# Graph network, one core: out-degrees from the finished counts, fewer and larger units of the build, more complement counts in attention, the last attention block tile by tile

### What is the reference?

```python
h = x                                                # layer 0, degrees clipped at 1
for _ in range(10):
    agg = segment_sum((h * deg_out[:, None] ** -0.5)[src], dst)
    h = 0.9 * agg * deg_in[:, None] ** -0.5 + 0.1 * x
x = layernorm(x + h)
agg = segment_sum(x[src] + edge_attr @ We + be, dst) # layer 1
x = layernorm(x + relu(batchnorm((agg + x) @ W1 + b1)) @ W2 + b2)
x = layernorm(x + two_hops(x) @ W.T + b + x @ Wr.T + br)   # layer 2
# layer 3: attention of 4 heads over the edges and a loop at each node
logits = leaky_relu(a_src[src] + a_dst[dst], 0.2)
alpha = softmax of logits over the edges of each dst
x = layernorm(x + segment_sum(xW[src] * alpha, dst).mean(heads) + bias)
```

### Which lines change?

The out-degrees no longer come from a one-hot array of their own (`oht`, with `tv16` and `kt1`): PE multiplies the identity with the counts of each window once they are in C, three windows later, and DVE sums 13 columns to one at the end. The units of the build are 3, 4 and 4 windows. In attention 111 of the 500 tiles use a complement where 48 did, in two buffers instead of one (the second shares its place with the identity), and 39 masks are fused where 67 were. In the last block PE takes the last 5 source tiles target tile by target tile, ACT and DVE evict each target tile as it is done, and the norm runs in two parts (3 and 2 target tiles).

```diff
-    RN = 1
+    RN = 2
+    STT_FIRST = (8, 18)
+    STT_LAST = (20,)
+    STT = ((9, 20), (8, 17), (8, 17), (8, 18), (8, 15, 20))
+    SPLIT_LAST = (1, 5, 16, 19, 22)
+    SPLIT = ((2, 13, 20, 22), (1, 4, 7, 10, 13, 16, 19, 22), (1, 4, 7, 10, 13, 16, 19, 22), (1, 4, 7, 10, 13, 16, 19, 22), (1, 7, 19))
...
+    LATE = 5
+    FRONT = 3
...
-    UNITS = ((0, 3), (3, 6), (6, 9), (9, WG))
-    U = 3
+    UNITS = ((0, 3), (3, 7), (7, WG))
+    U = 4
+    LAG = 3
...
-        Nr = sb("Nr", [P, RN, NG * P], F16)
+        Nr1 = sb("Nr1", [P, NG * P], F16)
+        Nr = (Nr1[:], spare[:].bitcast(F16))
...
         def by_act(h, b, t):
-            return t % 10 != 8 if h == H - 1 or b in (0, NG - 1) else t % 5 != 3
+            return t not in (STT_FIRST if (h, b) == (0, 0) else STT_LAST if h == H - 1 and b else STT[b])
         def steps(h, b, t):
@@ -315,7 +320,7 @@
         def apart(h, b, t):
-            return h < H - 1 and (b in (1, 2) and t % 4 == 0 and t < T - 1 or b == 3 and t % 7 == 0)
+            return not ((h, b) == (H - 1, NG - 1) and t >= T - LATE - 1) and ((h, b) != (0, 0) and t in (SPLIT_LAST if h == H - 1 and b else SPLIT[b]))
...
             def positions(i, k):
                 par = k % 2
-                act.wait_ge(s_kt, i * 2 + (k + 1))
-                act.activation(kt1[:], ki[:, 0], ACT.Identity, bias=onesP[:]).then_inc(s_pl, 1)
                 act.wait_ge(s_ki, i * 2 + (k + 1))
                 act.activation(pl2[:, par], ki[:, 1, :, :, None].to_broadcast([P, WG, K, 2]), ACT.Copy).then_inc(s_pl, 1)
...
-                take(H - 1, NG - 1)
                 act.activation(small[0:1, 63:64], onesP[0:1, :], ACT.Sqrt)
-                root(3 * NB, NT)
+                act.wait_ge(s_post, H * NG - 1)
+                for j in range(NT):
+                    t = (NG - 1) * NT + j
+                    act.wait_ge(s_Mu, unit(H - 1, NG - 1, T - LATE) + j + 1)
+                    act.activation(r1[:, j], bank[:, BANKS[NG - 1][j], 0:2 * S1], ACT.Identity, scale=ex[:, 1, H - 1, t:t + 1]).then_inc(s_c2, 1)
+                for part_, (a_, z_) in enumerate(((0, FRONT), (FRONT, NT))):
+                    act.wait_ge(s_var, 3 * NB + part_ + 1)
+                    act.activation(sd[:, a_:z_], mv[:, a_:z_, 1], ACT.Sqrt, bias=eps_c[:]).then_inc(s_sd, 1)
+                act.wait_ge(s_rs, NB + 1)
+                for j in range(FRONT):
+                    t = (NG - 1) * NT + j
+                    last = act.activation(acc[:, t, :], acc[:, t, :], ACT.Identity, bias=small[:, 40 + j:41 + j], scale=small[:, 32 + j:33 + j])
+                last.then_inc(s_fin, 1)
...
-                elif step == 1:
+                else:
                     v.wait_ge(s_kt, i * 2 + (k + 1))
                     c.add(v.scalar_tensor_tensor(key2[:, par], dl16[:, :, :, None].to_broadcast([P, WG, K, 2]), float(T), ki[:, 0, :, :, None].to_broadcast([P, WG, K, 2]), ALU.mult, ALU.add))
                     c.add(v.tensor_scalar(woff[:], woff[:], float(W * WG), None, ALU.add))
                     if k:
                         v.wait_ge(s_ohused, i * (2 * WG) + (k - 1) * WG + AGO)
                     along(ohj[:, par], iota_j[:], dl16[:]).then_inc(s_ohj, 1)
-                    v.wait_ge(s_pl, i * 4 + (2 * k + 1))
-                    c.add(v.scalar_tensor_tensor(tv16[:], dl16[:], W - 0.5, kt1[:], ALU.is_lt, ALU.mult))
-                else:
-                    along(oht[:, par], iota_t[:], tv16[:]).then_inc(s_oht, 1)
...
-                o = u % SLOTS * U
-                v.wait_ge(s_ohused, i * (2 * WG) + (par * WG + AGO + (UNITS[u - SLOTS][1] if u >= SLOTS else UNITS[u + SLOTS][1] - WG)))
+                o = (par + u) % SLOTS * U
+                v.wait_ge(s_ohused, i * (2 * WG) + (par * WG + AGO + (UNITS[u - SLOTS][1] if u >= SLOTS else UNITS[u + NU - SLOTS][1] - WG)))
...
-            v.tensor_scalar(nrm[:, 2, :], pdeg[:, 0:T], 1.0, None, ALU.max).then_inc(s_dmax, 1)
-            v.tensor_reduce(chk[:, 2:3], pdeg[:, 0:T], AX, ALU.add).then_inc(s_degacc, 1)
+            sent = small[:, 32:32 + T]
+            c.add(v.tensor_reduce(sent, pdeg[:, 0:KEY].rearrange("p (t j) -> p t j", j=W), AX, ALU.add))
+            c.here()
+            v.tensor_scalar(nrm[:, 2, :], sent, 1.0, None, ALU.max).then_inc(s_dmax, 1)
+            v.tensor_reduce(chk[:, 2:3], sent, AX, ALU.add).then_inc(s_degacc, 1)
...
-                evicted(H - 1, NG - 1)
-                post(H - 1, NG - 1)
-                v.wait_ge(s_post, H * NG)
-                norm(3 * NB, acc[:, (NG - 1) * NT:T, :], NT, acc[:, (NG - 1) * NT:T, :]).then_inc(s_fin, 1)
+                def tile_in(j):
+                    t = (NG - 1) * NT + j
+                    v.wait_ge(s_c2, TURN[H - 1, NG - 1, j] + 1)
+                    v.scalar_tensor_tensor(r1[:, j], bank[:, BANKS[NG - 1][j], 2 * S1:4 * S1], ex[:, 3, H - 1, t:t + 1], r1[:, j], ALU.mult, ALU.add).then_inc(s_ring, 1)
+                def joined(a_, z_):
+                    v.wait_ge(s_ring, TURN[H - 1, NG - 1, z_ - 1] + 1)
+                    c.add(v.scalar_tensor_tensor(q[:, a_:z_], r1[:, a_:z_, S1:2 * S1], 1.0 / LO, r1[:, a_:z_, 0:S1], ALU.mult, ALU.add))
+                    c.here()
+                    c.add(v.tensor_scalar(rd[:, a_:z_], q[:, a_:z_, D], 1e-16 * XS, float(H), ALU.add, ALU.mult))
+                def shares(a_, z_):
+                    c.here()
+                    c.add(v.reciprocal(rd[:, a_:z_], rd[:, a_:z_]))
+                def added(a_, z_):
+                    c.here()
+                    for j in range(a_, z_):
+                        t = (NG - 1) * NT + j
+                        c.add(v.scalar_tensor_tensor(acc[:, t, :], q[:, j, 0:D], rd[:, j:j + 1], acc[:, t, :], ALU.mult, ALU.add))
+                def moments(a_, z_):
+                    c.here()
+                    for j in range(a_, z_):
+                        c.add(v.bn_stats(small[:, 6 * j:6 * j + 6], acc[:, (NG - 1) * NT + j, :]))
+                    c.here()
+                    for j in range(a_, z_):
+                        last = v.bn_aggr(mv[:, j, :], small[:, 6 * j:6 * j + 6])
+                        if j < z_ - 1:
+                            c.add(last)
+                    last.then_inc(s_var, 1)
+                def inverse(a_, z_, m):
+                    v.wait_ge(s_var, m)
+                    v.wait_ge(s_sd, m)
+                    c.add(v.reciprocal(small[:, 32 + a_:32 + z_], sd[:, a_:z_]))
+                    c.here()
+                for j in range(FRONT):
+                    tile_in(j)
+                joined(0, FRONT)
+                tile_in(FRONT)
+                shares(0, FRONT)
+                added(0, FRONT)
+                for j in range(FRONT + 1, NT):
+                    tile_in(j)
+                moments(0, FRONT)
+                joined(FRONT, NT)
+                shares(FRONT, NT)
+                inverse(0, FRONT, 3 * NB + 1)
+                v.scalar_tensor_tensor(small[:, 40:40 + FRONT], mv[:, 0:FRONT, 0], -1.0, small[:, 32:32 + FRONT], ALU.mult, ALU.mult).then_inc(s_rs, 1)
+                added(FRONT, NT)
+                moments(FRONT, NT)
+                inverse(FRONT, NT, 3 * NB + 2)
+                for j in range(FRONT, NT):
+                    t = (NG - 1) * NT + j
+                    v.tensor_scalar(acc[:, t, :], acc[:, t, :], mv[:, j, 0:1], small[:, 32 + j:33 + j], ALU.subtract, ALU.mult).then_inc(s_end, 1)
...
+            def window(i, par, w, first):
+                g = i * 2 + par
+                wi = g * WG + w
+                r = w % RING
+                u = [u_ for u_ in range(NU) if UNITS[u_][0] <= w][-1]
+                o = (par + u) % SLOTS * U + w - UNITS[u][0]
+                if w == UNITS[u][0]:
+                    pe.wait_ge(s_oh, g * NU + (u + 1))
+                pe.wait_ge(s_evict, wi + (1 + AGO - back(w)))
+                for q_, (k, j0, j1) in enumerate(PART):
+                    a_ = OK[k] + T * (j0 - NODES[k][0])
+                    pe.matmul(pk[r][:, T * j0:T * j1], ohp[:, o, k], ohk[:, o, a_:a_ + T * (j1 - j0)], start=q_ == 0, stop=q_ == len(PART) - 1)
+                if not (first and w < LAG):
+                    pe.wait_ge(s_evict, wi + (1 + AGO - LAG))
+                    sums_of(wi - LAG, False)
+                if w in (0, HALVES[1][0]):
+                    pe.wait_ge(s_lo, g * 2 + (1 + (w > 0)))
+                if w == 0:
+                    pe.matmul(pea[par][0:65, 0:3 * (TP - NW)].rearrange("p (a j) -> p a j", a=3), ident16[:, 0:65], C[:, 0:3, NW:TP], start=True, stop=False)
+                for k, (j0, j1) in enumerate(NODES):
+                    ch = w * K + k
+                    last = pe.matmul(pea[par][0:65, w * W + j0:w * W + j1], eahl[:, ch, :], ohj[:, par, j0:j1, ch], start=False, stop=w == WG - 1 and k == K - 1)
+                last.then_inc(s_ohused, 1)
+            def sums_of(wi, stop):
```

(96 more changed lines are left out.)

38 lines of the change are left out of this document (18 added, 20 removed).

### What did one profiled run look like?

One profiled execution on the slowest core, in us unless ns is written; L12 is line 12 of the kernel. 1 busy time (PEld: TensorE's weight loads), 2 busy tenths in 40 slices (PEclk: granted clock), 3 DMA queues, 4 the chain that ended last, 5 costly groups with the idle time before them and its releaser, 6 DMA issues.

```text
span 1250.5 us, 40195 instructions
## 1 busy us (share of the span) xinstructions
PE 1156.8 (93%) x16748; PEld 1079.2 (86%) x16748; DVE 874.4 (70%) x2389; ACT 631.8 (51%) x1161; POOL 60.9 (5%) x110
## 2 busy tenths in 40 slices
PE   2888898889999999999998999599999999999996
PEld 2888888888999999999963999489989988998996
DVE  3999999987434344343641544788888888887887
ACT  1676767670000000000112412688898888888986
POOL 1000000001111111111000012000000000000000
PEclk7755555668999999999999799699999999999998
DMA  4544454420000000000000000000000000000000
GB/s 75 75 63 67 67 72 64 66 46 9 3 3 2 3 3 3 2 3 2 3 2 1 2 3 2 2 1 2 2 2 2 2 2 2 2 2 2 7 13 12
DMA packets 133025, 21.72 MB, mean 17 GB/s; under 512 B 132239, under 2 KB 132623, under 8 KB 132876
## 3 DMA queue, kind: packets, MB, share of 16 engines
q1 hardware_dynamic: 128904, 18.88, 9.9%
q10 hardware_dynamic: 3972, 0.68, 0.3%
HBM read 18.74 MB, written 0.80 MB: 16 GB/s over the span
## 4 chain that ended last, share of the span: by engine, by line
PE 71%; DVE 20%; issue 4%; ACT 3%; DMA 1%; DVEq 0%; SPq 0%; ACTq 0%; POOL 0%
PE bank L1831 32%; PE bank L1959 18%; PE bank L1955 9%; DVE ohk L1004 7%; DVE ohp L1006 4%; PE bank L1774 3%; DVE raw L994 2%; PE bank L1766 2%; DVE Mr L1519 1%; PE bank L1673 1%; PE bank L2018 1%; ACT Mr L916 1%; PE bank L1758 1%; PE bank L1930 1%; DVE oht L964 1%
## 5 line engine op out<-in xcount | busy, mean ns | idle before, releaser
L1831 PE MATMUL bank<-GH,C 128*128 128x128 f16 x7100 | 397.9, 219 | 0.0
L1831 PEld LDWEIGHTS bank<-GH,C 128*128 128x128 f16 x7100 | 396.9, 98 | 0.1
L1959 PE MATMUL bank<-F,Mr 128*128 128x260 f16 (+1 forms) x2520 | 343.2, 268 | 6.7 <-DVE Mr L1519 5.1
L1959 PEld LDWEIGHTS bank<-F,Mr 128*128 128x128 f16 x2520 | 219.0, 98 | 30.6 <-DVE Mr L1519 5.9
L1519 DVE TENSOR_TENSOR Mr<-Mr,C 128x640 f16<-128x640 f16 x433 | 196.4, 486 | 47.2 <-ACT Mr L916 45.9
L758 ACT ACTIVATE plo<-bank 128x256 f32<-128x256 f32 (+1 forms) x84 | 30.2, 361 | 363.0 <-PE bank L1831 346.6
L1955 PE MATMUL bank<-FN,C 128*128 128x130 f16 x2260 | 209.6, 220 | 0.0
L1163 DVE TENSOR_TENSOR S<-bank,plo 128x256 f32<-128x256 f32 (+1 forms) x84 | 33.2, 395 | 209.3 <-ACT plo L758 209.3
L916 ACT ACTIVATE Mr<-eaT 128x640 f16<-128x640 f32 x218 | 164.9, 822 | 16.9 <-PE bank L1959 16.0
L916 ACT ACTIVATE Mr<-cold,eaT 128x640 f16<-128x640 f32 x215 | 162.7, 823 | 19.1 <-PE bank L1959 18.3
L1955 PEld LDWEIGHTS bank<-FN,C 128*128 128x128 f16 x2260 | 164.0, 98 | 9.5 <-DVE r L1428 0.5
(11 more groups left out here) (254 smaller groups left out, 985.6 us busy)
## 6 DMA issues: line engine op xcount, KB each, us to landing
raw<-in_edges_dram SPq DMA_DIRECT2D x237, 68.0 KB, 2.2
xs<-in_x_dram SPq DMA_DIRECT2D x1, 800.0 KB, 4.5
out_dram<-xs SPq DMA_DIRECT2D x4, 160.0 KB
dsts<-in_dst_dram SPq DMA_DIRECT2D x1, 465.0 KB
raw<-in_edges_dram ACTq DMA_DIRECT2D x5, 68.0 KB, 3.1
cold<-in_L_gnn_W_dram ACTq DMA_DIRECT2D x2, 64.0 KB
z<-in_L_gnn_att_src_dram SPq DMA_DIRECT2D x1, 128.0 KB, 2.9
z<-in_L_gnn_att_dst_dram SPq DMA_DIRECT2D x1, 128.0 KB, 3.1
```

What stands on the lines that cost most here:

```text
L1831: last = pe.matmul(bank[:, b, jj * 2 * D:(jj + 1) * 2 * D], C[:, t, (t0 + jj) * P:(t0 + jj + 1) * P], GH[:, par, t, :], start=t == 0 and j ...
L1959: return pe.matmul(bank[:, k, a_:z_], Mr[:, mi % RB, j * P:(j + 1) * P], F[:, t, a_:z_], start=start, stop=t == T - 1)
```

### What were the times without the change?

| what | value |
|---|---|
| time of the profiled execution | 1252.43 us |
| its span | 1250.5 us |
| PE busy | 1156.8 us (93%) |
| DVE busy | 874.4 us (70%) |
| ACT busy | 631.8 us (51%) |
| PE waits at L1670 for `ohp` | 43.3 us in 22 waits |
| C times FN, L1955 | 2260 products, 209.6 us |
| mask times step on DVE, L1519 | 433 instructions, mean 486 ns |
| fused mask on DVE, L1526, from 830 to 1240 us | 65 instructions, mean 876 to 877 ns |
| the scalar engine's first eviction behind the last product | starts at 1240.32 us |

### What did the forecast say?

The vector engine paces the build, the tensor engine nearly meeting it; in attention all three engines come close to full. 1251.6 - 16 (build) - 10 (attention) - 2.5 (end) + 0.5 (degrees) = 1223.6; predicted 1224 us, range 1208 to 1240.

### Faster or slower?

New time over old: 0.972, so faster.

| | before | after |
|---|---|---|
| time, median | 1251.7 us | 1216.99 us |
| ratio to before, 95% interval | | 0.972 (0.9703 to 0.9737) |
| span of the profiled execution | 1250.5 us | 1215.7 us |
| granted clock, whole span | 0.894 | 0.971 |

The change made the kernel 34.7 us faster. The starts of four products divide the 34.8 us between the two spans. The first product of the first hop starts at 284.1 us before and at 261.5 us after: the part up to the hops gives 22.6 us. The first product with a mask starts at 803.4 and 780.6 us, so the hops and layers between give 0.2 us. The last such product starts at 1240.0 and 1207.1 us: attention gives 10.1 us. What stands behind it takes 10.5 and 8.6 us: 1.9 us.

A forecast was written before the change was run, and what follows sets the result against it.

The forecast's parts named there:

- attention: Attention: 63 more complements save the tensor engine 17 us, of which 10 us expected, all three engines coming close to full.
- the end of the kernel: Behind the last product: 10 us of eviction and norm become 2.5 us less; summing the degrees adds 0.5 us.
- The largest term, the build: Build of the counts: a group falls 0.75 us to 10.65 us, times 22 groups is 16 us.
- The price of the removed work: Build: vector engine loses 0.73, about 0.15 and about 0.2 us a group, leaving about 10.3 us of 11.4.
- this wait: Build before the change: the tensor engine waits about 2 us in each group.
- The step that failed: Build: 10.65 us a group taken, between vector engine's 10.3 us and tensor engine's about 10.9 us at low clock.
- The 10.9 us: Build: tensor engine's eleven windows at the low clock, each going from 0.89 to about 1.0 us.
- The way to the other side: Build: clock stays low, windows of 1.2 us make it 30 us longer, time about 1268 us; slower given 0.05.

### Why was the prediction right, and where its steps were off?

The kernel was forecast at 1224 us, 1208 to 1240, and took 1216.99 us (from 1251.7). The direction and the three places of the gain (the build of the counts, attention, the end of the kernel) were right. The largest term, the build, was too small, because one step behind it failed.

**The main cause is vector-engine work taken out of the build of the counts.** A group of 11 windows fell from 11.39 to 10.33 us, and over the build that is 22.3 us of the 34.8 us between the two spans. Over 21 groups, from the product that opens the first to the one that opens the last, the traces show for the vector engine:

| kernel | group, us | vector engine busy, us | idle, us | granted clock |
|---|---|---|---|---|
| before | 11.39 | 11.39 | 0.00 | 0.59 |
| changed | 10.33 | 10.30 | 0.04 | 0.98 |
| changed, identity products behind the build | 10.41 | 10.37 | 0.04 | 0.50 |
| changed, units of 3, 3, 3 and 2 windows | 10.80 | 10.68 | 0.13 | 0.88 |
| changed, one-hot work back on the vector engine | 11.98 | 11.23 | 0.75 | 0.79 |
| before, one wide product added to each window | 11.91 | 11.47 | 0.44 | 0.86 |

In the first three rows the vector engine has next to no idle time and the group is as long as its work. The third row shows that the higher clock is not the source of the gain: with the identity products (identity times the counts of a window, 325 columns) moved out of the windows the tensor engine ran at 0.50 of its clock, and a group still took 10.41 us. That kernel also spares the tensor engine four small products a window. But before the change the tensor engine waited about 1.3 us in each group for the vector engine's arrays (10.2 us in 8 waits from 100 to 200 us), so its own work was not what held the group up. (The forecast read this wait as about 2 us; the 43.3 us in 22 waits hold a first one of 12.7 us.)

**The price of the removed work came out in the sum and not in its parts.** Taking 0.73 us for the one-hot array, 0.15 us for a small instruction and 0.2 us for five instructions of a unit from 11.4 us gave 10.3 us, and 10.33 us was measured. Put back one at a time, the five instructions brought 0.38 us of work, nearly twice the forecast, and the one-hot work 0.93 us; together that is 1.31 us, where the change took away 1.09 us. So the close hit of the sum is in part luck. A single instruction looks dearer than these five: between one of 600 elements of 472 ns and one of 904 elements of 629 ns, both of the kernel with the products moved out, lie 0.52 ns an element, and 472 - 600 x 0.52 leaves 160 ns that do not depend on the size. Back to back, part of it overlaps with the neighbour: 0.38 us for five instructions is 0.076 us each. The Trainium skill says on the page "VectorE: DVE Perf Modes", in the section "The TRN2 errata — SBUF-src ops pay a fixed extra latency per instruction", that a large tile pays this latency once and many small tiles pay it each time, and it puts the measured fixed term of one instruction, a copy of 2048 elements, at about 150 cycles; at the 0.96 GHz of that page this is an estimate of 156 ns. The trace agrees for the duration of a single instruction, with 160 ns.

**The step that failed is the mean between two levels of the clock.** The forecast had the tensor engine need about 10.9 us a group at the low clock and the vector engine 10.3 us, took 10.65 us between the two and so 16 us for the build. The clock was 1.00 in most of the build, not between. The vector engine was busy in all of the time there and the tensor engine idle for 31 to 33% of it. The part up to the hops gave 22.6 us, so this term missed by 6.6 us. The 10.9 us was too low as well: its own terms, 0.89 - 0.16 + 0.28 = 1.01 us a window, give 11.1 us, and the kernel with the one-hot work put back shows windows of 1.03 us at the low clock, 11.3 us a group, before any waiting. The way to the other side has a slip too: windows of 1.2 us would make the build 40 us longer and not 30, and the time about 1279 us. No run came near it.

**The clock is a condition of the gain, not its source.** A wide product added to each window of the kernel before raised the clock in the build from 0.54 to 0.84 and 0.89 and cost 11 us (1264.14 against 1252.97 us). Taken out of the windows of the changed kernel, the wide product left the clock at 0.50 and the group as short as it was. But a window that holds the product takes 1.03 us at the low clock and 0.60 us at the high one. Eleven at the low clock are 11.3 us, more than the 10.33 us of a group. From this, the changed kernel would lose most of its gain in the build if its clock were low; no run shows it with its own vector-engine work. The Trainium skill says on the page "TensorE: Matmul & The Clock Gate", Part 1, that "the default state is throttled, and activity releases the throttle". The runs agree that the level follows what the engine is given: a wide product added to each window raised it, and the wide products taken out lowered it from 1.00 to 0.50. The share of busy time did not tell the level here: 85% to 86% busy at 0.50 in the kernel with the products moved out, 67% to 69% busy at 1.00 in the changed one.

**The undone parts cost more than they are worth alone.** Units of 3, 3, 3 and 2 windows cost 10 us and the one-hot work 34 us (1251.25 us, with 1252.97 us for the kernel before beside it: nearly the whole gain of the change gone). Together that is nearly twice the gain of the build. In both the clock in the build was lower than in the changed kernel (0.88 and 0.79) and the vector engine had idle time, with the one-hot work 0.75 us a group: it waited for the scalar engine, which was itself late behind the tensor engine. Stretches with much idle time stand behind stretches of a low clock, and the fastest of its ten runs had the highest clock. That the lower clock is the reason is argued from this and not shown by a run of its own.

**Attention came as forecast.** A complement lets the tensor engine take two products of 130 columns instead of one of 260 and one of 130; 63 more of them take 17 us of columns away by the forecast, of which 10 us were expected, as the vector and scalar engines were near full. Attention took 426.5 us instead of 436.6 us. The tensor engine's busy time fell by 15.2 us and its idle time rose by 5.1 us. The scalar engine is busy for 392.4 of 426.7 us and the vector engine for 384.9 us. Moving the eviction one tile earlier took the 4.9 us of waits for it out of the list, brought 2.6 us more of waits for masks, and left attention at 426.9 us: that one wait is not what is missing of the gain. The vector engine waited 31.8 us for the scalar engine's steps, so late masks point to the scalar engine rather than to the vector engine; no run took work off either of them, and the limit stays argued. With the old tables and the old place of the eviction put back the kernel took 1227.22 us and attention 437.2 us, so these are the whole of this term to within about 1 us.

**The end of the kernel** gave 1.9 us of 2.5 us forecast (10.5 to 8.6 us from the start of the last product with a mask). With the old tables put back and the new order kept it was 8.7 us. The new order was not taken out by itself.

### What carries over to other kernels?

Where an engine is busy in all of a stretch, price the work that is taken from it and count on that, by its busy time in a kernel that differs in that work alone. Where work is moved to an engine whose clock may be low, add up what it needs at the low clock before calling it free: here 11.3 us stood against 10.3 us. A clock between the two levels in a profile is a mean over phases, so forecast each level with its own limit and not the middle. Undo one part at a time before calling a part cheap: in this build, where two engines were near balance, the parts did not add up.

### What did the runs show of the hardware that was not expected?

The granted clock of the build between 100 and 200 us was 0.54 before, 1.00 after, and exactly 0.50 with the identity products moved out, although the tensor engine's busy share was 0.88, 0.68 and 0.85 in these three. With the one-hot work put back the tensor engine had the same products as in the changed kernel, yet its clock in the build was 0.79 and the runs of one and the same kernel lay between 1239.87 and 1252.31 us, where the kernel before kept within 1252.08 to 1254.09 us beside it. And the identity product with its 325 columns takes 0.152 us when it stands alone behind the build at a clock of 1.00. Five products of 260 columns took 0.55 us in attention before, at the same clock, by which 325 columns would take an estimated 0.138 us. The source of the identity product lies in 25 pieces of 13 columns, and whether the pieces are the reason was not tried.
